# Query, key and value products as three fp32r products each, an earlier second index tile, and a new sequence of calls

## The diff under test

It has three parts. First, the query, key and value products take operands split in high and low parts and become three fp32r products each. ScalarE casts the weights (`attention_high`) and VectorE subtracts (`attention_low`), in three pieces of 128x512; the third norm is copied to `n_hi` and VectorE makes its low half (`ln_low(3, b)`). The low parts of the weights lie where the weights lay. Second, the second index tile is loaded ahead of x, its powers and masks come ahead of the first norm's statistics, and three of its four lookup groups ahead of that norm's transposes. Third, many calls of ScalarE, VectorE and TensorE change places, one of GpSimd (`t_pow(0)`) as well; all that moves are calls, with the work in them unchanged.

```diff
+        w_at = top[0]
         qkw = sb("qkw", [P, KT, 2 * D], F32)
         vow = sb("vow", [P, 2, KT, D], F32)
+        qkw_lo = sb_at("qkw_lo", [P, KT, 2 * D], F32R, w_at)
+        v_lo = sb_at("v_lo", [P, KT, D], F32R, w_at + 4 * KT * 2 * D)
...
+        qkw_hi = sb_at("qkw_hi", [P, KT, 2 * D], F32R, idx_at + 4 * QC)
+        v_hi = sb("v_hi", [P, KT, D], F32R)
...
+            load_idx(1)
             load_x(0)
-            load_idx(1)
             load_idx(2)
...
-                dst = n_f if k % 2 else n_hi
+                dst = n_f if k == 1 else n_hi
...
+            def attention_high(n):
+                if n == 0:
+                    act.wait_ge(att_in, 16 * 4)
+                    act.wait_ge(pw_ok, 2 * NL)
+                dst = qkw_hi[:, :, n * D:(n + 1) * D] if n < 2 else v_hi[:]
+                src = qkw[:, :, n * D:(n + 1) * D] if n < 2 else vow[:, 0, :, :]
+                s.activation(dst, src, ACT.Copy).then_inc(aw_hi, 1)
...
+            def attention_low(n):
+                dst = qkw_lo[:, :, n * D:(n + 1) * D] if n < 2 else v_lo[:]
+                src = qkw[:, :, n * D:(n + 1) * D] if n < 2 else vow[:, 0, :, :]
+                high = qkw_hi[:, :, n * D:(n + 1) * D] if n < 2 else v_hi[:]
+                v.tensor_tensor(dst, src, f32(high), ALU.subtract)._wait_ge(aw_hi, n + 1).then_inc(aw_lo, 1)
...
@@ VectorE, start: the new order @@
             first_masks(1)
+            powers(1, 0)
+            powers(1, 1)
+            softplus(3)
+            masks(1)
             ln_stats(1, 0)
             ln_stats(1, 1)
...
@@ VectorE, ahead of and in the attention @@
+            attention_low(0)
...
+            attention_low(1)
             f_low(0, 1)
-            ternary_hat(1)
-            ternary_sub(1)
+            attention_low(2)
+            add_to_x(2, 0)
             f_mult(1, 1)
-            add_to_x(2, 0)
...
+            ln_low(3, 0)
...
+            ln_low(3, 1)
...
@@ TensorE @@
                 if t == 0:
-                    pe.wait_ge(att_in, 16 * 4)
+                    pe.wait_ge(aw_lo, 2)
...
-                products([(bank[QK_BANK[t]][:], [(n_f[:, f, tok], qkw[:, f, :]) for f in range(KT)])], True, True,
-                         ln_n[3], b + 1).then_inc(qk_z, 1)
+                z = bank[QK_BANK[t]][:]
+                products([(z, [(n_hi[:, f, tok], w[:, f, :]) for f in range(KT) for w in (qkw_hi, qkw_lo)])], True, False, ln_n[3], b + 1)
+                products([(z, [(n_lo[:, f, tok], qkw_hi[:, f, :]) for f in range(KT)])], False, True, ln_lo[3], b + 1).then_inc(qk_z, 1)
...
+                if b == 0:
+                    pe.wait_ge(aw_lo, 3)
+                pe.wait_ge(ln_lo[3], b + 1)
-                products([(z[:, m, :], [(vow[:, 0, f, m * P:(m + 1) * P], n_f[:, f, seq(b)]) for f in range(KT)])
+                products([(z[:, m, :], [(w[:, f, m * P:(m + 1) * P], h[:, f, seq(b)])
+                                        for f in range(KT) for w, h in ((v_hi, n_hi), (v_lo, n_hi), (v_hi, n_lo))])
...
             lookup(1, 0)
+            lookup(1, 1)
+            lookup(1, 2)
             ln_turn(1, 0)
             ln_turn(1, 1)
-            lookup(1, 1)
             gate(1, 0)
             gate(0, 0)
-            lookup(1, 2)
             lookup(1, 3)
...
```

More of the change, by code:

```diff
@@ L226, in build @@
         ln_xe, ln_xo, ln_t, ln_n = [per_norm(n) for n in ("ln_xe", "ln_xo", "ln_t", "ln_n")]
-        ln_lo = [None, None, sem("ln_lo_2"), None, sem("ln_lo_4")]
+        ln_lo = [None, None] + [sem(f"ln_lo_{k}") for k in range(2, 5)]
+        aw_hi, aw_lo = sems("aw_hi aw_lo")
         g_z, g_t = [[sem(f"{n}_{i}") for i in "xa"] for n in ("g_z", "g_t")]
@@ L425, in _ @@
             t_sum_up(2, 1)
-            t_pow(0)
             t_sum_up(3, 1)
             t_sum_up(4, 1)
+            t_pow(0)
             t_sum_up(5, 1)
@@ L556, in _ @@
             softplus(2)
+            ln_norm_odd(1, 0)
             lookup_high(0)
-            ln_norm_odd(1, 0)
             ln_copy(1, 0)
@@ L561, in _ @@
             decay_square(0, 0)
+            decay(0, 0)
             gate_tanh(1, 1, 0)
-            gate_tanh(0, 0, 0)
-            decay(0, 0)
-            gate_tanh(0, 1, 0)
             lookup_high(1)
             decay_square(1, 0)
+            gate_tanh(0, 0, 0)
+            gate_tanh(0, 1, 0)
             multiplier(0)
@@ L578, in _ @@
             gate_tanh(1, 0, 1)
+            gate_tanh(1, 1, 1)
+            ternary_mean(0, 0)
             decay_square(0, 1)
-            ternary_mean(0, 0)
+            decay_square(1, 1)
             ln_norm_odd(2, 0)
+            lookup_high(5)
             ternary_mean(0, 1)
-            lookup_high(5)
             ln_copy(2, 0)
-            gate_tanh(1, 1, 1)
-            ternary_abs(1)
-            decay_square(1, 1)
+            clear_gap()
             decay(0, 1)
+            decay(1, 1)
             lookup_high(6)
-            decay(1, 1)
             f_silu(0, 0)
             multiplier(1)
-            clear_gap()
+            f_high(0, 0)
             ternary_sign(0)
-            f_high(0, 0)
             lookup_high(7)
+            ternary_abs(1)
+            attention_high(0)
             f_silu(1, 0)
             lookup_high(8)
-            ternary_sign(1)
+            f_high(1, 0)
+            attention_high(1)
             f_silu(2, 0)
             ternary_mean(1, 0)
+            ternary_sign(1)
             f_silu(3, 0)
-            f_high(1, 0)
+            f_high(2, 0)
+            ternary_mean(1, 1)
             f_silu(4, 0)
-            f_high(2, 0)
+            f_high(3, 0)
             ln_norm_odd(2, 1)
-            f_high(3, 0)
+            ln_copy(2, 1)
             f_high(4, 0)
-            ln_copy(2, 1)
-            ternary_mean(1, 1)
             f_silu(5, 0)
             ternary_out(0)
+            attention_high(2)
             f_high(5, 0)
@@ L615, in _ @@
             f_high(0, 1)
+            ternary_abs(2)
             f_silu(1, 1)
-            ternary_abs(2)
             f_silu(2, 1)
@@ L622, in _ @@
             ln_norm_odd(3, 0)
+            f_high(2, 1)
             f_silu(3, 1)
             ln_copy(3, 0)
+            ternary_mean(2, 1)
+            ternary_out(1)
             f_silu(4, 1)
-            f_high(2, 1)
+            qk_even(0)
             f_high(3, 1)
-            ternary_mean(2, 1)
             f_high(4, 1)
-            ternary_out(1)
-            qk_even(0)
             f_silu(5, 1)
             ternary_abs(3)
+            ternary_sign(3)
             f_high(5, 1)
@@ L636, in _ @@
             s_exp(0, 1)
+            ternary_mean(3, 0)
             ternary_out(2)
-            ternary_mean(3, 0)
             v_copy(0)
+            ternary_mean(3, 1)
             ln_norm_odd(3, 1)
             pb_copy(0)
-            ternary_mean(3, 1)
             ln_copy(3, 1)
-            ternary_sign(3)
             ternary_abs(4)
@@ L648, in _ @@
             ternary_out(3)
-            v_copy(1)
+            ln_norm_odd(4, 0)
             ternary_mean(4, 0)
-            ln_norm_odd(4, 0)
             ln_copy(4, 0)
@@ L656, in _ @@
             t_silu(0, 0)
-            ternary_sign(5)
[L658 to L674, removed]
+            v_copy(1)
+            t_silu(1, 0)
+            ternary_abs(5)
+            t_square(0, 0)
+            pb_copy(1)
+            t_high(0, 0)
+            t_high(1, 0)
+            t_silu(2, 0)
+            ternary_out(4)
+            ternary_mean(5, 0)
+            t_silu(3, 0)
+            t_square(1, 0)
+            t_high(2, 0)
+            t_square(2, 0)
+            ternary_mean(5, 1)
+            t_square(3, 0)
+            t_high(3, 0)
+            t_silu(4, 0)
+            ternary_sign(5)
+            t_high(4, 0)
             t_silu(5, 0)
-            t_high(4, 0)
-            ln_norm_odd(4, 1)
             t_square(4, 0)
             t_silu(6, 0)
+            ln_norm_odd(4, 1)
             t_square(5, 0)
             ln_copy(4, 1)
-            t_high(5, 0)
-            t_high(6, 0)
             t_square(6, 0)
             t_silu(7, 0)
+            t_high(5, 0)
             t_square(7, 0)
@@ L688, in _ @@
             t_high(0, 1)
+            t_silu(1, 1)
             t_square(0, 1)
-            t_silu(1, 1)
             ternary_out(5)
+            t_square(1, 1)
             t_silu(2, 1)
-            t_square(1, 1)
             t_silu(3, 1)
             t_high(1, 1)
+            t_square(2, 1)
             t_high(2, 1)
+            t_square(3, 1)
             t_high(3, 1)
-            t_square(2, 1)
             t_silu(4, 1)
-            t_square(3, 1)
+            t_square(4, 1)
             t_silu(5, 1)
             t_high(4, 1)
+            t_high(6, 0)
             t_high(7, 0)
-            t_square(4, 1)
             t_silu(6, 1)
@@ L709, in _ @@
             t_high(5, 1)
+            t_high(6, 1)
             t_square(7, 1)
-            t_high(6, 1)
             t_high(7, 1)
@@ L951, in _ @@
             table_parts()
-            gate_bias()
             table_spread(0)
```

(163 more changed lines are left out.)

4 lines of the change are left out of this document (1 added, 3 removed).

## The computation

```python
x = x + _L0_attn_ref(_layernorm(x), ...)   # block-diagonal gates and a linear recurrence
x = x + _L0_ffn_ref(_layernorm(x), ...)    # weights are lut[idx], 16 values, silu(gate) * up, down
x = x + _L1_attn_ref(_layernorm(x), ...)   # below
x = x + _L1_ffn_ref(_layernorm(x), ...)    # ternary weights, silu(gate) * up, rms norm, down

def _L1_attn_ref(x, Wq, Wk, Wv, Wo):
    q = jnp.einsum('bse,ef->bsf', x, Wq)
    k = jnp.einsum('bse,ef->bsf', x, Wk)
    v = jnp.einsum('bse,ef->bsf', x, Wv)
    qT, kT, vT = (jnp.swapaxes(a, 1, 2) for a in (q, k, v))
    attn_scores = jnp.einsum('bes,bfs->bef', qT, kT) / np.sqrt(8)
    attn_weights = jax.nn.softmax(attn_scores, axis=-1)
    attn_output = jnp.swapaxes(jnp.einsum('bef,bfs->bes', attn_weights, vT), 1, 2)
    return jnp.einsum('bsf,fg->bsg', attn_output, Wo)
```

## Baseline

| what | before |
|---|---|
| time, median of 3 runs | 124.13 us (124.04 to 124.53) |
| the profiled execution, its own time | 124.21 us |
| its span, slowest core (all cores) | 122.7 us (121.5 to 122.7) |
| TensorE matmul busy | 115.2 us, 94% |
| VectorE busy | 99.8 us, 81% |
| ScalarE busy | 87.3 us, 71% |
| GpSimd busy | 29.5 us, 24% |
| TensorE's share of the chain that ended last | 82% |
| VectorE's share of that chain | 10% |
| TensorE's waits: blank tile, fourth norm's low half, second mask, normalized tile | 2.2, 1.2, 0.5, 0.4 us |
| granted clock of TensorE | 1.00 |

### One profiled run, no edit

How to read it: one execution, slowest core, us unless ns; L and a number is a source line. 1 busy time by engine, 2 the same in 40 slices (tenths; PEclk the granted TensorE clock), 3 DMA queues, 4 the chain that set the end, 5 groups by cost and what they waited for, 6 DMA issues and landing times.

```text
span 122.7 us, 2859 instructions; the slowest of 8 cores (121.5 to 122.7 us)
## 1 busy us (share of the span) xinstructions
PE 115.2 (94%) x1051; PEld 88.1 (72%) x1051; DVE 99.8 (81%) x251; ACT 87.3 (71%) x172; POOL 29.5 (24%) x55
## 2 busy tenths in 40 slices
PE   2998899999999999999999999999969999999990
PEld 1346455664475679998995788666669999999990
DVE  2599999999697999999867698199587999976661
ACT  4102699939899995786379568687799999678720
POOL 6508603303000000320220002201300456327720
PEclk9999999999999999999999999999999999999999
DMA  3986099994000000023006001500430000000022
GB/s 38 160 214 232 18 70 206 288 160 56 0 0 5 3 0 5 0 32 53 0 3 74 17 0 17 71 0 0 45 46 0 0 0 0 3 5 0 0 86 88
DMA packets 5950, 6.12 MB, mean 50 GB/s; under 512 B 560, under 2 KB 5168, under 8 KB 5936
## 3 DMA queue, kind: packets, MB, share of 16 engines
q1 hardware_dynamic: 3792, 4.36, 13.6%
q0 software_dynamic: 2144, 1.57, 12.1%
HBM read 6.98 MB, written 0.52 MB: 61 GB/s over the span
## 4 chain that ended last, share of the span: by engine, by line
PE 82%; DVE 10%; DMA 3%; issue 1%; POOL 1%; ACT 0%; SPq 0%; DVEq 0%
PE bank L1202 57%; PE bank L1251 17%; PE bank L1219 3%; DMA idx<-first_idx 3%; PE bank L1303 2%; PE bank L1382 1%; DVE mask L847 1%; DVE xr L946 1%; DVE xn L812 1%; DVE power L833 1%; PE bank L1270 1%; DVE power L823 1%; POOL ln_rs L389 1%; DVE mask L840 1%; DVE n_lo L816 1%
## 5 line engine op out<-in xcount | busy, mean ns | idle before, releaser
L1251 PE MATMUL bank<-mask,table 128*32 128x512 fp8e4 (+1 forms) x384 | 22.4, 376 | 0.5 <-DVE mask L847 0.5
L389 POOL TENSOR_TENSOR ln_rs<-ln_ve,minus_half 128x2 f32<-128x2 f32 x8 | 7.0, 880 | 53.6 <-DVE ln_ve L802 53.5
L1251 PEld LDWEIGHTS bank<-mask,table 128*32 128x32 bf16 x384 | 10.6, 95 | 10.1 <-issue 1.9
L1202 PE MATMUL bank<-n_hi,tw 128*128 128x256 f32 x64 | 16.7, 296 | 1.2 <-DVE n_lo L816 1.2
L1202 PE MATMUL bank<-n_lo,tw 128*128 128x256 f32 x64 | 15.8, 282 | 0.0
L394 POOL TENSOR_TENSOR t_acc<-t_acc,t_sq 128x256 f32<-128x256 f32 x12 | 10.2, 848 | 18.2 <-ACT t_sq L552 17.8
L1202 PEld LDWEIGHTS bank<-n_hi,tw 128*128 128x128 f32 x64 | 12.2, 191 | 1.8 <-DVE n_lo L816 1.8
L1202 PE MATMUL bank<-n_hi,fw_hi 128*128 128x256 f32 x44 | 13.2, 301 | 0.0
L1202 PE MATMUL bank<-n_hi,fw_lo 128*128 128x256 f32 x44 | 12.4, 282 | 0.0
L1202 PE MATMUL bank<-n_lo,fw_hi 128*128 128x256 f32 x44 | 12.4, 282 | 0.0
L1202 PEld LDWEIGHTS bank<-n_lo,tw 128*128 128x128 f32 x64 | 12.2, 191 | 0.1
(11 more groups left out here) (142 smaller groups left out, 310.3 us busy)
## 6 DMA issues: line engine op xcount, KB each, us to landing
q_b<-w_gu POOLq DMA_DIRECT2D x4, 256.0 KB, 6.0
idx<-gu_idx SPq DMA_DIRECT2D x3, 256.0 KB, 6.7
idx<-dn_idx SPq DMA_DIRECT2D x3, 256.0 KB, 4.8
xr<-L_attn_x SPq DMA_DIRECT2D x2, 256.0 KB, 6.1
q_b<-w_pr POOLq DMA_DIRECT2D x2, 256.0 KB, 4.5
out<-xr SPq DMA_DIRECT2D x4, 128.0 KB, 1.9
idx<-gr_idx SPq DMA_DIRECT2D x2, 192.0 KB, 3.5
idx<-first_idx SPq DMA_DIRECT2D x2, 128.0 KB, 3.4
```

Source lines behind the costliest of these rows:

```text
L389: g.tensor_tensor(rs[k][:, tiles(b)], ve[k][:, tiles(b)], minus_half[:], ALU.pow)._wait_ge(ln_ve[k], b + 1).then_inc(ln_rs[k], 1)
L1202: ins = mm(place, l, r, start=first and begins, stop=last and i == len(terms) - 1, skip_group_check=True)
L1251: last = mm(lookup_bank(l)[j * QUAD:(j + 1) * QUAD, :], table[:, e, k, :], hit[:, j, 0:w, e], start=(e, k) == (0, 0), stop=(e, k) == (GROU ...
```

## Measured

Run time went down by 1.0%.

| what | before | after |
|---|---|---|
| time, median | 124.22 us (124.04 to 124.53) | 123.12 us (123.03 to 123.17) |
| ratio of after to before | | 0.990, 95% interval 0.9884 to 0.9915 |
| profiled execution, its own time | 124.21 us | 123.17 us |
| span, slowest core (all cores) | 122.7 us (121.5 to 122.7) | 121.6 us (121.0 to 121.6) |
| TensorE, VectorE, ScalarE busy | 115.2, 99.8, 87.3 us | 114.2, 102.6, 88.2 us |

By the medians the kernel became 1.10 us faster, 0.9%; by the ratio it is 1.0%.

A forecast was written before the change was run, and what follows sets the result against it. TensorE, busy for 115.2 of 122.7 us, was taken to bound the kernel. Products 2.0 plus start 0.3 minus new waits 0.6 gave 1.7 us gained, so 122.4 us, range 121.2 to 124.2, with 0.78 for faster.

The forecast's parts named there:

- The size of the products: Query, key and value products on TensorE: 10.3 us in fp32 become 8.3 us in fp32r, so TensorE loses 2.0 us.
- All on the path: Query, key and value products: the whole 2.0 us taken from TensorE was claimed to shorten the run.
- The start, 0.3 us: Kernel start: second mask's 0.54 us wait removed, normalized tile covered, first gate waits for a copy; 0.3 us net gain.
- The loss, 0.6 us of new waits for VectorE: Between 45 and 64 us VectorE has 1.88 us free against 2.8 us asked; 0.6 us of new waits expected.
- The rival, VectorE overfilled before and in the attention: VectorE delays third norm, scores, fourth norm by 1 us, remaining reordering 1.5 us: 124.9 us; only same 0.13, slower 0.09 given.

## Afterwards

### Why the prediction was right, and where its sum was off

The measured time fell from 124.22 to 123.12 us. The main cause is that TensorE, which bounds the kernel, makes the query, key and value products in less time: with everything else of the changed kernel kept, casts, subtractions and waits included, and only these products back in fp32, it took 124.80 us, 1.7 us more. The new order costs a part of that, but without it the gain did not arrive. The four cases, each as a ratio to the kernel before on its chip:

| | old order | new order and start |
|---|---|---|
| fp32 products | 1 | 1.0068 |
| three fp32r products | 1.015 | 0.990 |

Each half alone made the kernel slower; together they make it faster. The upper right case is 1.0039 if the casts and subtractions are kept, so order and start alone cost 0.4 to 0.7%. The lower left case holds for one set of places of the added calls; that no small rearrangement of the old order would do is not shown.

**The size of the products: right.** The prediction took 2.0 us from TensorE, with 0.225 and 0.121 us for each fp32r product of 512 and 256 columns. The trace after shows 1.40 us for a query-key tile (1.72 us before), so 0.233 us for each of its six products, and 1.43 us for the twelve products of one sequence's values (1.73 us before), 0.119 us each: 1.88 us less in all. A fp32 product of 512 columns took 1.72 / 2 = 0.86 us, four times the 0.21 us of a bf16 product of that width. The Trainium skill, "FP8 and Floating Point Precision", section "TensorE Precision Notes", says that true fp32 takes four passes through the array; the trace agrees. So three slightly slower passes (3 x 0.233 = 0.70 us) stood against four (0.86 us), a factor of 0.81, and this is where the 1.28 us of the four query-key tiles come from; for the values the factor is 0.83.

**"All on the path": nearly.** On core 7 the stretch from the third norm's transposes to the last layer's first product shrank from 26.60 to 24.99 us, 1.61 us. The prediction held that all the time taken from TensorE shortens the run. The 0.3 us missing are the first sequence's values product, which runs beside the norm of the second sequence: from the addition to x to that norm's transposes it is 3.86 us before and 3.85 us after. The prediction added every product without asking which other chain ended beside it; here that chain is the norm's statistics on VectorE, its power on GpSimd and its tiles.

**The start, 0.3 us: right.** The second index tile loaded and masked ahead of x was to give 0.3 us net. With the old start put back the kernel took 123.53 us, 0.4 us more. The waits for the second mask and the normalized tile (0.5 and 0.4 us on the slowest core before) go, and a wait of 0.7 us for the first norm's copy ahead of the gates comes, as predicted; but the lookups done meanwhile are out of the way later. From the first norm's transposes to those of its second half, core 7 took 11.32 us before and 10.94 us after.

**The loss, 0.6 us of new waits for VectorE: wrong in kind and too small.** The prediction set the 1.9 us that VectorE had free between 45 and 64 us against the 2.8 us asked of it there, as if all else stayed. The new order moves other work away: VectorE is busy there for 17.34 us on core 7, against 17.12 us before, though the 2.1 us of subtractions of the weights are in it, and the rest shows up from 64 to 70 us (5.22 against 3.84 us) and from 78 to 90 us (9.84 against 8.63 us), where it had room. TensorE waits no longer for VectorE than before (1.0 against 1.2 us for the fourth norm's low half). What did cost is the order: from the first norm's second half to the third norm core 7 took 39.38 us against 38.97 us, and from the last layer's first product to the first sums of squares 16.66 us against 16.33 us; in the new order with fp32 products and without the casts and subtractions the two were 39.34 and 16.65 us too, and with the last layer's calls back in the old order the second was 16.32 to 16.34 us on the four cores that kept the full clock. With 0.1 us from there to the second sums, that makes 0.8 us. That the forecast 0.6 us lies near it is chance, as the waits it stood for did not come. In the tail idle time of TensorE makes up 0.08 of the 0.33 us (ScalarE's tile of the fourth norm's second half stands behind other calls); for the rest, and for the 0.4 us ahead of the third norm, the records show TensorE busy throughout in both, and which of the moved calls costs them stays open.

On core 7 the stretches add up to 1.61 + 0.38 - 0.41 - 0.33 - 0.09 = 1.16 us up to the second sums of squares. The measured time fell by 1.10 us, and the prediction had 1.7 us.

**The rival, VectorE overfilled before and in the attention: it is real, and the new order removes it.** The prediction gave it as the strongest way to no gain, at 124.9 us. With the products changed and the old order kept the kernel took 126.35 us: TensorE waited 0.98 and 1.13 us for VectorE's copies of the query-key tiles and twice 0.3 us for its halves of the feed-forward layer, where neither the kernel before nor the changed one waits for any of them.

### What to carry to other kernels

Where one engine bounds the kernel and a change moves work from it to a second one, time all four combinations of change and order, not two: here either alone lost, with the added calls at the places tried, and both together won. Count as gain only those pieces of shortened work that no other chain runs beside, and ask of every early end which call of a third engine now comes too late; a copy ahead of a norm that had cost nothing cost 0.6 us once the scores ended 1.6 us earlier. Free time of an engine in one stage says little by itself when the order is changed too; count the free time over all stages into which its work may slide.

### What the runs showed of the hardware

Short waits close together came with a fall of TensorE's clock. With the last layer's calls in the old order TensorE waited 0.6 us and 1.2 us within 2.5 us, was busy for 2.2 of 4 us, and then ran at a granted clock of 0.50, 1.2 GHz, for about 3 us on core 7; products of 256 columns followed each other after 0.21 us, not 0.12 us, and such cores ended about 1.4 us later. It met one to four cores in ten of twelve executions, and cores as idle kept the full clock. In the changed kernel, with one wait of 1.0 us there, none of four executions showed it. A core with the same mean clock of 0.986 also stood in 2 of 40 executions of the kernel before, which has one wait of 1.2 us there; no trace shows at which place it fell. Moving two calls of ScalarE behind the norm took both the 0.6 us wait and the fall away (123.16 us, against 124.97 us). The Trainium skill, "TensorE: Matmul & The Clock Gate", section "What's actually happening", has only two levels for this clock, half and full; the 0.50 of the window that lies wholly inside the fall agrees, and the 0.80 and 0.85 beside it are windows in which it changed.

A fp32r product is not as fast as a quarter of an fp32 product: 0.233 us against 0.215 us at 512 columns (0.86 / 4) and 0.119 us against 0.108 us at 256 (1.73 us for the four fp32 products of one sequence's values, 1.73 / 16).
